# Cross attention in steps of two pairs, its mask added to the scores by VectorE

## The chip, the cores and the metric

One core of a Trainium2 chip runs the whole program in one launch. The metric is device time in microseconds (us). TensorE (PE; PEld is its weight load) multiplies matrices into PSUM, eight banks of 512 fp32 numbers for each of 128 partitions; VectorE (DVE) and ScalarE (ACT) read and write PSUM and SBUF; GpSimd (POOL) works on SBUF only; SyncE (SP) issues transfers. Each engine runs its own list of instructions in order and waits on semaphores for the others.

## The reference

```python
# x = ctx: 64 sequences of 64 tokens of 128 numbers; latents = layer_norm(x): the same count
xn, ln = layer_norm(ctx, g_media, b_media), layer_norm(latents, g_latent, b_latent)
q = heads(ln @ Wq) * 64 ** -0.5                  # 16 heads of 64
k, v = heads(concat([xn, ln]) @ Wkv)             # 128 keys for each sequence
sim = where(mask of the first 64 keys, -max, q @ k.T)
x = x + tanh(g_xattn) * ((softmax(sim) @ v) @ Wout + bout)
x = x + tanh(g_ffn) * two_layers(layer_norm(x))  # local attention with rotary positions, then a gated MLP
```

Everything is fp32. The change is in the first part, the cross attention, alone.

## The kernel before

**Folded weights.** The prologue transposes Wq, Wk and Wv and forms for each of the 16 heads one 128x128 matrix `Am` (Wq of the head times Wk transposed) and one matrix `Bm` (Wv times Wout). So the queries are the normalised latents times `Am`, scores are those queries against the normalised tokens themselves, and the output is the sum over heads of (probabilities times tokens) times `Bm`.

**Pairs and units.** Two sequences make a pair, 32 pairs in all. A pair is worked in four units of one sequence and eight heads; a unit's tile is 128 rows (two heads by 64 queries) by 4 groups by 128 keys, 512 columns, one PSUM bank. There are 128 units. Per unit the chain is: `scores` on PE (four fp32 matmuls, L466, and one bf16 matmul of ones against `mask_row` that adds the mask in the bank, L471); `softmax_first` on DVE (maximum L930, subtraction into SBUF L933); `exps` on ACT (one instruction of 512 columns, L746); `softmax_second` on DVE (sum L938, reciprocal L940); the product with the reciprocal on POOL (L1267); `probs_transposed` on PE (L456); the high part of the transposed probabilities on ACT (`PTh`, L737) and the low part on DVE (`PTl`, L969); `mixed` on PE, three fp32r matmuls of 512 columns on high and low parts (L482); a copy to `YT` on ACT (L753). Per pair there are also 16 `queries` matmuls (L448), 16 `cross_out` matmuls (L491), both plain fp32 of 128 columns, and small work: layer norm of the next tokens and of the result (`row_stats`, `second_variance`, `latents_rstd`, `normalise`, `x1_stats`, `x1_normalise` on DVE, powers and scalings on POOL).

**Order.** It is written out by hand. Each engine has a function `body` that lists its own steps; PE's runs the scores of unit n beside the transposes of unit n-3, the queries of the pair to come and the `mixed` of the pair before. Two banks take scores in turn: scores of unit n wait for the subtraction of unit n-2. A `Fori` loop repeats two pairs. After the last pair DVE signals `s_A`, upon which SP loads MLP weights and moves tiles, and the two layers (`att_loop`, `mlp_loop`) begin.

Of the kernel before, what the change touches and what calls it, by code (L numbers as in the profile page):

```python
# [7 lines left out]
u8 = mybir.dt.uint8  # L8
# [100 lines left out]
def build(nc, x, ctx_t, mask, g_x, g_f, wq, wkv, wout, bout, g_media, b_media, g_latent, b_latent,  # L109
# [4 lines left out]
    with stack:  # L114
# [5 lines left out]
        def sem(name):  # L120
# [14 lines left out]
        ones = sb("ones", [P, P], bf16)  # L135
        mask_row = sb("mask_row", [P, NB, SEQ], bf16)
# [27 lines left out]
        QP = sb("QP", [P, 2, 2, XH, SEQ])
        YT = sb("YT", [P, 2, XH, 2, SEQ])
# [8 lines left out]
        mask_u8 = YTf[0:1, 3 * XH * DH:3 * XH * DH + NB * SEQ // 4].bitcast(u8).rearrange("p (b s) -> p b s", s=SEQ)  # L174
# [8 lines left out]
        Wh = sb("Wh", [P, 3 * INNER], fp32r)  # L183
        Wl = sb("Wl", [P, 3 * INNER], fp32r)
# [44 lines left out]
        nTh = sb("nTh", [P, 512], fp32r)  # L229
        nTl = sb("nTl", [P, 512], fp32r)  # L230
# [3 lines left out]
        u = sb("u", [P, 2, 3, 512])  # L234
# [53 lines left out]
        def _(sp):  # L288
# [4 lines left out]
            sp.dma_start(XC[SEQ:P, 0:FIRST, :], x[0:FIRST].rearrange("b s d -> s b d")).then_inc(s_in[0], 16)  # L293
            sp.dma_start(Wout[:, :, :], wout.rearrange("(c p) o -> p c o", p=P)).then_inc(s_wo_, 16)
# [108 lines left out]
        def _(pe):  # L403
# [32 lines left out]
            def keys_transposed(t, par):  # L436
                pe.wait_ge(s_KN, t + 1)
                wait(pe, s_KTe, t)
                for b in range(2):
                    last = nc.tensor.transpose(bank[KT_BANK][:, b * KEYS:(b + 1) * KEYS],  # L440
                                               KN[:, par, b, :], ident[:, :])
                last.then_inc(s_KT, 1)

            def queries(t, par, c):
                pe.wait_ge(s_KTe, t + 1)
                wait(pe, s_Qe, 4 * t + c - 1)
                for i in range(4):
# [11 lines left out]
            def scores(t, par, uu):
                n, b, half = 4 * t + uu, uu // 2, uu % 2  # L460
                pe.wait_ge(s_Qe, 4 * t + 2 * half + 2)
                pe.wait_ge(s_KTe, t + 1)
                wait(pe, s_sub, n - 1)
                for i in range(4):
                    h = 8 * half + 2 * i
                    nc.tensor.matmul(bank[S_BANK[uu % 2]][:, i * P:(i + 1) * P], QP[:, par, b, h:h + 2, :],  # L466
                                     KT[:, par, b, :], start=(i == 0), stop=False, skip_group_check=True)

                m = mask_row[:, bass.ds(2 * t + b, 1), :].to_broadcast([P, 4, SEQ])
                sv = bank[S_BANK[uu % 2]][:, :].rearrange("p (a k) -> p a k", a=4)[:, :, 0:SEQ]  # L470
                nc.tensor.matmul(sv, ones[:, :], m,  # L471
                                 start=False, stop=True, skip_group_check=True).then_inc(s_S, 1)
# [13 lines left out]
            def cross_out(t, par, quarter):  # L486
                if quarter == 0:
                    pe.wait_ge(s_Ye, 4 * t + 4)
                    wait(pe, s_xa, t)
                for h in range(4 * quarter, 4 * quarter + 4):  # L490
# [914 lines left out]
```

## Time and profile before

| | |
|---|---|
| median of 3 runs | 1218.87 us (1216.74 to 1224.81) |
| the profiled execution | 1211.18 us, span 1209.4 us |
| cross attention in the span | the first product with a reciprocal at 39.04 us, the last at 545.35 us |
| granted TensorE clock, mean | 0.984 |

A page of the profile gives the busy time of each engine. The rows used below are its groups of instructions by line with the mean duration of one, sums by stretch of time, and the timeline, where each row has the start, the duration, engine, line and tile, and in brackets the idle time before it and who ended that. Instructions of one engine overlap at their ends, so the next start, not the duration, tells what one costs its engine. L numbers are lines of the kernel before.

### The profile page before, as it was taken

How to read it: one execution, taken by the hardware profiler on the slowest of the kernel's cores; microseconds unless marked ns; L12 is line 12 of the kernel's file. 1: busy time of each engine (PE TensorE's matmuls, PEld its weight loads, DVE VectorE, ACT ScalarE, POOL GpSimd, SP SyncE). 2: the span in 40 equal slices, each digit the busy share in tenths (PEclk: the TensorE clock that was granted, in tenths of full speed). 3: DMA queues.
4: the chain of work that ended last, by engine and by line, in shares of the span. 5: the costliest groups of instructions: out<-in, count | busy, mean ns of one | idle time of the engine just before them, and what ended most of it. 6: DMA issues, size and time to landing. Idle time of an engine off the chain costs nothing.

```text
span 1209.4 us, 32596 instructions
## 1 busy us (share of the span) xinstructions
PE 1124.5 (93%) x11224; PEld 984.4 (81%) x11224; DVE 1018.3 (84%) x2256; ACT 672.0 (56%) x1315; POOL 730.1 (60%) x920
## 2 busy tenths in 40 slices
PE   6899999999999999997899999979959999999797
PEld 5799999999999999995787777757747777777586
DVE  3899999999999999985888888848758888888596
ACT  2555555555555655553666666733336666666432
POOL 4455445555545555545888888831248888888234
PEclk8999999999999999998999999989989999999999
DMA  9300000000001000001111111100011111111001
GB/s 214 81 2 0 0 0 0 0 0 0 0 0 41 0 0 0 2 1 30 30 28 29 28 27 27 23 24 28 1 37 29 30 26 30 27 27 22 6 18 53
DMA packets 75045, 27.88 MB, mean 23 GB/s; under 512 B 56883, under 2 KB 72925, under 8 KB 74846
## 3 DMA queue, kind: packets, MB, share of 16 engines
q1 hardware_dynamic: 73244, 26.53, 9.7%
q8 instruction: 41, 0.67, 0.2%
q10 hardware_dynamic: 1730, 0.43, 0.2%
q14 instruction: 30, 0.25, 0.1%
HBM read 12.30 MB, written 2.10 MB: 12 GB/s over the span
## 4 chain that ended last, share of the span: by engine, by line
PE 70%; DVE 17%; issue 7%; ACT 2%; POOL 1%; DMA 1%; DVEq 1%; ACTq 0%; SPq 0%; POOLq 0%
PE bank L562 9%; PE bank L491 7%; PE bank L448 6%; PE bank L609 5%; PE bank L466 5%; PE bank L645 5%; PE bank L569 5%; PE bank L592 4%; PE bank L482 4%; PE bank L577 3%; PE bank L585 3%; PE bank L456 3%; PE bank L551 3%; DVE Pr L933 3%; DVE mx L930 2%
## 5 line engine op out<-in xcount | busy, mean ns | idle before, releaser
L1267 POOL TENSOR_TENSOR Pr<-Pr,rc 128x512 f32<-128x512 f32 x128 | 133.1, 1040 | 219.1 <-DVE rc L940 219.1
L737 ACT ACTIVATE PTh<-bank 128x512 fp32r<-128x512 f32 x128 | 76.4, 597 | 171.8 <-PE bank L456 171.8
L491 PE MATMUL bank<-Bm,YT 128*128 128x128 f32 x1024 | 137.5, 278 | 5.8 <-ACT YT L753 4.6
L466 PEld LDWEIGHTS bank<-KT,QP 128*128 128x128 f32 x1024 | 133.6, 191 | 10.8
L448 PE MATMUL bank<-KT,Am 128*128 128x128 f32 x1024 | 136.7, 278 | 0.5 <-ACT KT L726 0.5
L491 PEld LDWEIGHTS bank<-Bm,YT 128*128 128x128 f32 x1024 | 124.3, 192 | 13.9 <-ACT YT L753 12.5
L466 PE MATMUL bank<-KT,QP 128*128 128x128 f32 x1024 | 134.9, 275 | 0.0
L448 PEld LDWEIGHTS bank<-KT,Am 128*128 128x128 f32 x1024 | 126.0, 194 | 0.9 <-ACT KT L726 0.9
L746 ACT ACTIVATE Pr<-Pr 128x512 f32<-128x512 f32 x128 | 80.6, 629 | 47.8 <-DVE Pr L933 45.5
L795 ACT ACTIVATE Pf<-Pf 128x512 f32<-128x512 f32 x64 | 40.4, 631 | 116.1 <-DVE Pf L1054 116.1
L930 DVE TENSOR_REDUCE mx<-bank 128x4 f32<-128x512 f32 x128 | 87.8, 686 | 18.0 <-PE bank L471 13.6
L1290 POOL TENSOR_TENSOR XC<-XC 128x512 f32<-128x512 f32 x64 | 80.9, 1278 | 30.3 <-DVE XC L1042 29.5
L933 DVE TENSOR_TENSOR Pr<-bank,mx 128x512 f32<-128x512 f32 x128 | 88.5, 691 | 10.8
L969 DVE TENSOR_TENSOR PTl<-bank,PTh 128x512 fp32r<-128x512 f32 x128 | 87.1, 680 | 4.4 <-ACT PTh L737 4.0
L938 DVE TENSOR_REDUCE sm<-Pr 128x4 f32<-128x512 f32 x128 | 86.4, 675 | 0.0
L1042 DVE TENSOR_TENSOR QP<-bank,RT 128x1024 f32<-128x1024 f32 x64 | 77.7, 1220 | 9.5 <-PE bank L562 6.9
L1290 POOL TENSOR_TENSOR qr<-QP 128x512 f32<-128x512 f32 x64 | 81.0, 1280 | 3.8 <-DVE QP L1042 3.3
L1042 DVE TENSOR_TENSOR XC<-bank,RT 128x1024 f32<-128x1024 f32 x64 | 77.7, 1219 | 6.4 <-PE bank L562 4.1
L456 PE MATMUL bank<-ident,Pr 128*128 128x128 f32 x512 | 77.3, 273 | 2.5 <-DVE PTl L969 1.7
L1071 DVE TENSOR_REDUCE ssc<-XC 128x16 f32<-128x1024 f32 x64 | 77.3, 1208 | 0.0
L732 ACT ACTIVATE QP<-bank 128x512 f32<-128x512 f32 x128 | 74.7, 584 | 4.0 <-PE bank L448 4.0
L753 ACT ACTIVATE YT<-bank 128x512 f32<-128x512 f32 x128 | 75.9, 593 | 1.6 <-PE bank L482 1.1
(174 smaller groups left out, 3150.1 us busy)
## 6 DMA issues: line engine op xcount, KB each, us to landing
VX<-V SPq DMA_DIRECT2D x128, 64.0 KB, 2.2
yc<-XC SPq DMA_DIRECT2D x64, 32.0 KB
yc<-XC SPq DMA_DIRECT2D x128, 15.8 KB
XC<-in_ctx SPq DMA_DIRECT2D x1, 1664.0 KB, 20.9
XC<-in_x SPq DMA_DIRECT2D x1, 1664.0 KB, 24.1
out<-XC SPq DMA_DIRECT2D x3, 512.0 KB, 3.2
QP<-in_L_xattn_Wkv SPq DMA_DIRECT2D x1, 1024.0 KB, 7.8
XC<-in_L_ffn_wqkv SPq DMA_DIRECT2D x2, 512.0 KB, 3.8
```

The costliest lines, as they stand in the source:

```text
L448: last = nc.tensor.matmul(bank[Q_BANK[c % 2]][:, i * P:(i + 1) * P], Am[:, 4 * c + i, :], KT[:, par, :, SEQ:KEYS], start=True, stop=True)
L456: last = nc.tensor.transpose(bank[PT_BANK][:, i * P:(i + 1) * P], Pr[:, uu, i, :], ident[:, :])
L466: nc.tensor.matmul(bank[S_BANK[uu % 2]][:, i * P:(i + 1) * P], QP[:, par, b, h:h + 2, :], KT[:, par, b, :], start=(i == 0), stop=False, sk ...
L491: last = nc.tensor.matmul(bank[OUT_BANK][:, 0:DIM], YT[:, par, h, :, :], Bm[:, h, :], start=(h == 0), stop=(h == XH - 1))
L562: last = nc.tensor.matmul(bank[w][:, :], l[:, p, :], r[:, w * 512:(w + 1) * 512], start=(k == 0), stop=(k == 2))
L930: dve.tensor_reduce(mx[:, uu, :], sv, AX.X, ALU.max).then_inc(s_max, 1)
L933: dve.tensor_tensor(Pr[:, uu, :, :], sv, mx[:, uu, :, None].to_broadcast([P, 4, KEYS]), ALU.subtract).then_inc(s_sub, 1)
L938: dve.tensor_reduce(sm[:, uu, :], Pr[:, uu, :, :], AX.X, ALU.add).then_inc(s_sum, 1)
L969: dve.tensor_tensor(PTl[:, uu % 2, :], bank[PT_BANK][:, :], PTh[:, uu % 2, :].bitcast(fp32), ALU.subtract).then_inc(s_PTl, 1)
L1042: return dve.tensor_tensor(rab[p][:, w, :, :, :], src[:, None, :, :].to_broadcast([P, 2, FH, DH]), RT[:, w, :, None, :].to_broadcast([P, 2 ...
L1267: pool.tensor_tensor(Pr[:, uu, :, :], Pr[:, uu, :, :], rc[:, uu, :, None].to_broadcast([P, 4, KEYS]), ALU.mult).then_inc(s_pn, 1)
L1290: last = pool.tensor_tensor(qr[p][:, w, :, :].rearrange("p h (s d) -> p h s d", s=2), cos, sin, ALU.add)
```

## The change

The units stay what they are, 128 of one sequence and eight heads, but a step now has two pairs, four sequences: eight units, first heads 0 to 7 of the four sequences, then heads 8 to 15. What changes in each:

- **Queries**: 256 columns (four sequences of latents) instead of 128, as three fp32r matmuls per head (high by high, high by low, low by high) instead of one fp32 matmul. The latents' high part is a second ACT copy out of the transposes' bank (`KLh`), the low part a DVE subtraction (`latents_low`). `Am` is kept as `Ah` and `Al`, with the scale of the scores in it.
- **Output**: also three fp32r matmuls of 256 columns per head, transposed (`Bh`, `Bl` stationary; `Yh`, `Yl` moving). ACT still copies each unit's mixed keys (`Yh`); a DVE subtraction per unit is new (`mixed_low`). Once a step DVE copies the sum out (`cross_outT`), PE transposes it back (`out_transposed`, two matmuls), DVE adds both pairs.
- **Mask**: SP loads it to all 128 partitions, POOL scales it into `mask_add`, DVE adds it to the scores in their bank (64 of each 128 columns). The bf16 matmul and `mask_row` go.
- **Softmax**: DVE writes the negated maximum; ACT reads the scores from their bank in four instructions of 128 columns, each with its own maximum as bias and with its sum to `sm`. The DVE subtraction and the DVE sum go. A bank of scores is now free when the exponentials are through.

```diff
@@ mask
-            act.dma_start(mask_u8[:, :, :], mask[None, :, :]).then_inc(s_msk, 16)
-            pool.memset(mask_row[:, :, :], 0.0).then_inc(s_mr, 1)
-            pool.tensor_scalar(mask_row[0:1, :, :], mask_u8[:, :, :], NEG, 0.0, ALU.mult, ALU.add).then_inc(s_mr, 1)
+            sp.dma_start(mask_u8[:, :, :], mask[None, :, :].to_broadcast([P, NB, SEQ])).then_inc(s_msk, 16)
             sp.dma_start(Wout[:, :, :], wout.rearrange("(c p) o -> p c o", p=P)).then_inc(s_wo_, 16)
...
             rows_rstd2(2, 0)
+            pool.wait_ge(s_msk, 16)
+            pool.tensor_scalar(mask_add[:, :, :], mask_u8[:, :, :], NEG, 0.0, ALU.mult, ALU.add).then_inc(s_mr, 1)
+            keys_low(0, 0, 0)
+            scale_keys(2, 0)
+            rows_rstd(3, 1)
+            rows_rstd2(3, 1)
@@ PE
+            def queries(q, c, hh, sp2, lats, bk, free):
+                for i in range(2):
+                    for k, (l, r) in enumerate(((Ah, KLh), (Ah, KLl), (Al, KLh))):
+                        last = nc.tensor.matmul(bank[bk][:, i * 256:(i + 1) * 256],
+                                                l[:, 8 * hh + 2 * c + i, :], r[:, sp2, :, :],
+                                                start=(k == 0), stop=(k == 2))
+            def scores(s, sp2, u):
+                wait(pe, s_exp, n - 1)
...
+            def cross_out(m, s, hh, c):
+                if c == 0:
+                    pe.wait_ge(s_Yl, m + 4)
+                for h in (2 * c, 2 * c + 1):
+                    for k, (l, r) in enumerate(((Bh, Yh), (Bh, Yl), (Bl, Yh))):
+                        last = nc.tensor.matmul(bank[OUT_BANK][:, 0:256], l[:, 8 * hh + h, :], r[:, hh, h, :],
...
@@ ACT
+            def exps(n, u4):
+                act.wait_ge(s_max, n + 1)
+                wait(act, s_PT, n - 3)
+                sv = bank[S_BANK[u4 % 2]][:, :].rearrange("p (h k) -> p h k", h=4)
+                for i in range(4):
+                    last = act.activation(Pr[:, u4, i, :], sv[:, i, :], ACT.Exp, bias=mx[:, u4, i:i + 1],
+                                          accum_out=sm[:, u4, i:i + 1])
+                last.then_inc(s_exp, 1)
...
@@ DVE
-                dve.tensor_reduce(mx[:, uu, :], sv, AX.X, ALU.max).then_inc(s_max, 1)
-                dve.tensor_tensor(Pr[:, uu, :, :], sv, mx[:, uu, :, None].to_broadcast([P, 4, KEYS]),
-                                  ALU.subtract).then_inc(s_sub, 1)
+                dve.tensor_tensor(sv[:, :, 0:SEQ], sv[:, :, 0:SEQ],
+                                  mask_add[:, bass.ds(4 * s + uu, 1), :].to_broadcast([P, 4, SEQ]),
+                                  ALU.add).then_inc(s_masked, 1)
+                dve.wait_ge(s_masked, n + 1)
+                dve.tensor_reduce(mx[:, uu, :], sv, AX.X, ALU.max, negate=True).then_inc(s_max, 1)
             def softmax_second(n, uu):
                 dve.wait_ge(s_exp, n + 1)
-                dve.tensor_reduce(sm[:, uu, :], Pr[:, uu, :, :], AX.X, ALU.add).then_inc(s_sum, 1)
+            def body(s, sp2):
+                for u in range(8):
+                    n, hh, b4, t = 8 * s + u, u // 4, u % 4, 2 * s + u // 4
+                    if valid(n - 4, UNITS):
+                        probsT_split(n - 4, u % 2)
+                    if u == 0 and valid(s - 2, SUPER):
+                        cross_outT(s - 2)
+                    if b4 == 3 and valid(t + 3, pairs):
+                        latents_low(t + 3, (2 * sp2 + hh + 3) % 4, KT_BANK)
+                    if valid(n, UNITS):
+                        softmax_first(n, s, b4)
+                    if valid(n - 5, UNITS):
+                        mixed_low(n - 5, ((u - 5) % 8) // 4, (b4 + 3) % 4)
...
+                    if valid(n, UNITS):
+                        softmax_second(n, b4)
```

On **DVE**, inside the loop, one unit stood so (`mx` and `sm` are maxima and sums, `rc` reciprocals, `bank` PSUM):

```order
L930 TENSOR_REDUCE mx<-bank 128x4 [waits scores]
L933 TENSOR_TENSOR Pr<-bank,mx 128x512 [waits probs_transposed,maxima]
L938 TENSOR_REDUCE sm<-Pr 128x4 [waits exps]
L940 RECIPROCAL rc<-sm 128x4 [waits sums]
L969 TENSOR_TENSOR PTl<-bank,PTh 128x512 [waits mixed_keys,probsT_in_sbuf]
```

Its sum and reciprocal were those of the unit before. Now a unit reads (here the third of a step, and the split that opens the fourth):

```order
L1009 TENSOR_TENSOR PTl<-bank,PTh 128x512 [waits mixed_keys,probsT_in_sbuf]
L951 REGISTER_ALU
L953 ISA [waits scores]
L953 TENSOR_TENSOR bank<-bank,mask_add 128x4x64
L957 TENSOR_REDUCE mx<-bank 128x4 [waits scores_masked]
L986 TENSOR_TENSOR Yl<-bank,Yh 128x8x64 [waits mixed_keys_high]
L961 RECIPROCAL rc<-sm 128x4 [waits exps_and_sums]
L1009 TENSOR_TENSOR PTl<-bank,PTh 128x512 [waits mixed_keys,probsT_in_sbuf]
L979 TENSOR_TENSOR KLl<-bank,KLh 128x128 [waits keysT_in_sbuf]
```

The reciprocal is that of the same unit, so DVE waits for ACT's exponentials between L986 and L961, and then for `PTh` before L1009. The third step has no small work in between; the others have theirs between L986 and L961.

On **ACT**, inside the loop, a unit before:

```order
L737 ACTIVATE PTh<-bank 128x512 [waits mixed_keys,probs_transposed]
L746 ACTIVATE Pr<-Pr 128x512 [waits shifted]
L729 REGISTER_ALU
L732 ACTIVATE QP<-bank 128x2x256 [waits scores,queries]
L753 ACTIVATE YT<-bank 128x8x64 [waits cross_out,mixed_keys]
```

and now:

```order
L748 ACTIVATE QP<-bank 128x4x128 [waits scores,queries]
L765 ACTIVATE Pr,sm<-bank,mx 128x128 [waits probs_transposed,negative_maxima]
L765 ACTIVATE Pr,sm<-bank,mx 128x128 x3
L753 ACTIVATE PTh<-bank 128x512 [waits mixed_keys,probs_transposed]
L773 ACTIVATE Yh<-bank 128x8x64 [waits cross_out_parts,mixed_keys]
```

The exponentials have moved ahead of `PTh`, which stood first in a unit; `PTh` is what DVE's next split waits for.

## Rows read from the trace of the kernel before

**Rows 1.** Sums by stretch: start:end, length, busy us of engines (instructions), PEclk, DMA share, GB/s.

```profile
200.00:300.00 100.00, 99.14 (x796) 93.84 (x796) 93.39 (x239) 57.75 (x111) 53.42 (x69) 1.00 0.00 0
```

**Rows 2.** Timeline of PE through one unit: start, duration, line, tile, count.

```profile
243.82 0.60 PE L456 MATMUL bank<-ident,Pr 128*128 128x128 f32 x4
244.26 1.06 PE L448 MATMUL bank<-KT,Am 128*128 128x128 f32 x8
245.07 0.47 PE L482 MATMUL bank<-PTh,KXh 128*128 128x512 f32 x1
...
245.85 1.05 PE L466 MATMUL bank<-KT,QP 128*128 128x128 f32 x8
246.74 0.27 PE L471 MATMUL bank<-mask_row,ones 128*128 x1
246.85 1.06 PE L491 MATMUL bank<-Bm,YT 128*128 128x128 f32 x8
247.74 0.49 PE L456 MATMUL bank<-ident,Pr 128*128 128x128 f32 x3
```

**Rows 3.** Timeline of POOL: two products with reciprocals, eight units apart.

```profile
241.68 1.04 POOL L1267 TENSOR_TENSOR Pr<-Pr,rc 128x512 f32<-128x512 f32 x1 [2.17 <-DVE rc L940]
...
274.37 1.04 POOL L1267 TENSOR_TENSOR Pr<-Pr,rc 128x512 f32<-128x512 f32 x1 [2.17 <-DVE rc L940]
```

**Rows 4.** Timeline of DVE through one unit.

```profile
244.18 0.68 DVE L930 TENSOR_REDUCE mx<-bank 128x4 f32<-128x512 f32 x1
244.99 0.69 DVE L933 TENSOR_TENSOR Pr<-bank,mx 128x512 f32<-128x512 f32 x1
245.59 0.67 DVE L938 TENSOR_REDUCE sm<-Pr 128x4 f32<-128x512 f32 x1
246.30 0.18 DVE L940 RECIPROCAL rc<-sm 128x4 f32<-128x4 f32 x1
246.40 0.68 DVE L969 TENSOR_TENSOR PTl<-bank,PTh 128x512 fp32r<-128x512 f32 x1
```

**Rows 5.** Timeline of ACT: a unit, and the exponentials of the next.

```profile
240.54 0.60 ACT L737 ACTIVATE PTh<-bank 128x512 fp32r<-128x512 f32 x1 [1.38 <-PE bank L456]
241.03 0.62 ACT L746 ACTIVATE Pr<-Pr 128x512 f32<-128x512 f32 x1
...
245.71 0.63 ACT L746 ACTIVATE Pr<-Pr 128x512 f32<-128x512 f32 x1 [0.65 <-DVE Pr L933]
```

**Rows 6.** Groups by line and shape, whole span: count | busy us, mean ns of one | idle before.

```profile
L753 ACT ACTIVATE YT<-bank 128x512 f32<-128x512 f32 x128 | 75.9, 593 | 1.6 <-PE bank L482 1.1
L854 ACT ACTIVATE QP<-bank,b1g 128x512 f32<-128x512 f32 x32 | 22.0, 689 | 68.6 <-PE bank L645 68.6
L828 ACT ACTIVATE hTh<-bank 128x128 fp32r<-128x128 f32 x64 | 17.7, 277 | 19.3 <-PE bank L616 15.0
L821 ACT ACTIVATE rl<-ss 128x16 f32<-128x16 f32 x64 | 13.3, 208 | 5.2 <-DVE ss L1073 5.2
L1083 DVE TENSOR_TENSOR hTl<-bank,hTh 128x128 fp32r<-128x128 f32 x64 | 18.6, 291 | 20.0 <-ACT hTh L828 17.7 <-issue 2.3
```

**Rows 7.** Timeline of the prologue: the mask's scaling, the second products, the first probabilities.

```profile
4.67 3.59 POOL L1236 TENSOR_SCALAR mask_row<-YT 1x4096 bf16<-1x4096 uint8 x1
19.14 5.32 PE L433 MATMUL bank<-QP,YT 64*128 64x128 f32 x32 [1.53 <-DMA QP<-in_L_xattn_Wout]
25.91 0.69 POOL L1196 TENSOR_TENSOR R<-V,mhb 128x2 f32<-128x2 f32 x1 [1.39 <-DVE V L911]
39.04 1.04 POOL L1267 TENSOR_TENSOR Pr<-Pr,rc 128x512 f32<-128x512 f32 x1 [1.92 <-DVE rc L940]
```

**Rows 8.** Page, what the DMA engines moved in each of 40 slices of the span.

```profile
GB/s 214 81 2 0 0 0 0 0 0 0 0 0 41 0 0 0 2 1 30 30 28 29 28 27 27 23 24 28 1 37 29 30 26 30 27 27 22 6 18 53
```

**Rows 9.** Timeline of the end of the cross attention: the last output and its normalisation.

```profile
552.80 3.84 PE L491 MATMUL bank<-Bm,YT 128*128 128x128 f32 x32 [0.69 <-ACT YT L753]
...
558.43 0.35 DVE L962 TENSOR_SCALAR XC<-X,MX,RX 128x128 f32<-128x128 f32 x1 [0.65 <-POOL RX L1220]
```

More of the change, by code:

```diff
@@ L455, in probs_transposed @@
                 for i in range(4):
-                    last = nc.tensor.transpose(bank[PT_BANK][:, i * P:(i + 1) * P], Pr[:, uu, i, :], ident[:, :])
+                    last = nc.tensor.transpose(bank[PT_BANK][:, i * P:(i + 1) * P], Pr[:, u4, i, :], ident[:, :])
                 last.then_inc(s_PT, 1)
[L459 to L463, printed above, removed]
-                for i in range(4):
[L465 to L472, printed above, removed]
@@ L484, in mixed @@
                 last.then_inc(s_Y, 1)
[L486 to L490, printed above, removed]
-                    last = nc.tensor.matmul(bank[OUT_BANK][:, 0:DIM], YT[:, par, h, :, :], Bm[:, h, :],
-                                            start=(h == 0), stop=(h == XH - 1))
-                if quarter == 3:
-                    last.then_inc(s_OUT, 1)
@@ new lines, in out_transposed @@
+            def out_transposed(s):
+                pe.wait_ge(s_oT, s + 1)
+                pe.wait_ge(s_KLl, min(2 * s + 8, pairs) if isinstance(s, int) else 2 * s + 8)
+                for i in range(2):
+                    last = nc.tensor.transpose(bank[KT_BANK][:, 256 + i * P:256 + (i + 1) * P],
+                                               outT[:, i * P:(i + 1) * P], ident[:, :])
+                last.then_inc(s_oTT, 1)
+            pe.wait_ge(s_av, 4)
+            keys_transposed(0, 0, 0, 0, 0)
@@ L536, in att_tile @@
+            body(0, 0)
+            body(1, 1)
+            with pe.Fori(1, SUPER // 2 - 1) as k:
+                body(k * 2, 0)
+                body(k * 2 + 1, 1)
+            for s in range(SUPER - 2, SUPER + 2):
+                body(s, s % 2)
             def att_tile(need, t, s4):
@@ L1029, in _ @@
             dve.wait_ge(s_xp, 16)
-            body(2)
-            with dve.Fori(2, pairs // 2 - 2) as k:
-                body(k * 2)
-            body(pairs - 4)
-            body(pairs - 2)
-            body(pairs)
-            body(pairs + 2)
+            body(2, 0)
+            body(3, 1)
+            with dve.Fori(2, SUPER // 2 - 1) as k:
+                body(k * 2, 0)
+                body(k * 2 + 1, 1)
+            for s in range(SUPER - 2, SUPER + 2):
+                body(s, s % 2)
```

448 lines of the change are left out of this document (237 added, 211 removed).

## The prediction, made before the changed kernel ran

> **What bounds the kernel now.** I read the sums by stretch first. In the middle of the cross attention PE is busy for 99.1 of 100 us at full clock, DVE for 93.4, ACT for 57.8, POOL for 53.4 [rows 1]. Then the timeline of PE, from start to start [rows 2]: four transposes 0.44 us, the eight records of four fp32 scores 0.89, the bf16 mask matmul of 256 columns 0.11, the output 0.89; queries and the three fp32r matmuls together 1.59, of which 0.89 are queries by the other two fp32 groups, so 0.70 are the three fp32r ones, 0.23 for each 512 columns. That is 3.92 us a unit, and two transposes of keys per pair at 0.11 add 0.06: 3.98. Eight units lie 32.69 us apart [rows 3], so a unit takes 4.09. PE's own list sets the pace, with 0.11 us of waits. At 24.5 units in 100 us DVE works 3.82 us a unit, ACT 2.36: DVE is close behind. The chain of one unit (scores, maximum, exponentials, transposes, split) is longer than 4 us, but before it was spread over two steps, so nobody waited for all of it at once.
>
> **PE.** The queries and the output leave (0.89 each), and the mask (0.11). Twelve fp32r matmuls of 256 columns come. The trace has none of that shape: below, half of a 512-column one gives 0.12 us, and the bf16 one of 256 columns 0.11; above, a whole one, 0.23, if the weights of each can't be loaded behind so short a matmul. I take 0.12, since the fp32 groups load weights for every record and still start one each 0.11 us [rows 2]. Two transposes per step of eight units add 0.03. PE then needs 3.98 - 1.89 + 1.44 + 0.03 = 3.56 us a unit; at the upper end 4.88.
>
> **DVE.** Out: the subtraction (0.69 long, the next starts after 0.60) and the sum (0.67) [rows 4], 1.27 of engine time. In: the mask's addition of 256 columns, between the 128-column subtraction at 0.29 [rows 6] and the 512-column one at 0.69 [rows 4], on the line between them 0.42; `mixed_low`, of the shape of the split, 0.68 less the 0.09 that the next one overlaps, 0.60; per pair a 128-column subtraction (0.20 of engine time, 0.05 a unit) and per eight units a copy of 256 columns (0.05). So 3.82 - 1.27 + 1.12 = 3.67 us.
>
> **ACT.** Out: the exponentials of 512 columns (0.5 of engine time). In: four of 128 columns from PSUM. One such copy takes 0.277, a bias from a tile adds 0.096 (0.689 against 0.593) [rows 6]: 0.37, and the next starts 0.11 before its end, as in [rows 5]. Without a price for the sums the four take 3 x 0.26 + 0.37 = 1.16 us. The trace shows no such sum. At least it is free; at most each is one more whole small instruction, 0.21 [rows 6], and the four take 2.0. I take a small instruction's time less the overlap, 0.10 each: E = 1.56 us. ACT then needs some 3.4 us a unit.
>
> By shares alone every engine is now below 4.09 us, and DVE's 3.67 over some 120 units at the steady pace would give 50 us back. I do not forecast that, because of what waits for what.
>
> **The new loop.** DVE runs in order: split, mask addition, maximum, `mixed_low`, small work, reciprocal, next split. The next split needs `PTh`, which ACT makes behind the exponentials of the unit whose maximum DVE has just found. So one turn goes: split 0.59, mask addition 0.42 and 0.04 until its own result can be read (the gap between sum and reciprocal [rows 4]), maximum 0.68, 0.03 to ACT [rows 4, 5], E, `PTh` to its end 0.49 (it starts 0.11 early), 0.03 to DVE. That is L = 2.28 + E = 3.84 us, while PE is not in it. Before, DVE read the sum of the unit before and ACT made `PTh` ahead of the exponentials, so no such turn was closed in one unit.
>
> A step takes the longer of L and of DVE's work in it, and what is lost is not caught up. Eight steps hold 8 x 3.67 = 29.4 us of DVE work, unevenly. The third has no small work: 0.59 + 0.46 + 0.60 + 0.60 + 0.10 = 2.35, so 1.5 us are lost; the seventh has one `x1_stats`, some 0.7, and loses 0.8. In the fourth and eighth DVE asks for `KLh` right behind its split, some 1.1 us after the exponentials end; ACT gets to it after `PTh`, `Yh`, `KT` and `KLh`, some 1.5 us after: 0.4 lost twice. The others lie between 3.7 and 4.3, and the lighter ones lose 0.2 in all. Sum 32.7 us, 4.09 a unit: what PE takes now. The steady part changes by nothing, and each 0.1 us in L is worth up to 12 us, 1% of the kernel.
>
> **Prologue.** SP loads half a megabyte of mask in front of Wout: at 214 GB/s [rows 8] 2.4 us, and the second products wait for Wout [rows 7], so they begin at 21.5 instead of 19.14 and end at 26.9. DVE then has the last low parts of `Bm` (1.3), PE the transposes and ACT and DVE the first latents (2.0), until 30.2. Only then comes `second_variance` of the third pair, POOL's power for it (at 25.91 before), and behind that the scaling of the mask, 3.59 us, which before lay at 4.67 beside the loads [rows 7]. Behind it POOL has `keys_low`, `scale_keys` and a power (four of 0.7), for which DVE waits in front of its loop: first mask addition near 38.9, first product with a reciprocal near 41.7 instead of 39.04: 2.7 us late. Nothing covers that.
>
> **End.** Half of the output is already summed: 24 narrow matmuls, 2.9 us, against 3.84 [rows 9]. But ahead of them stands one more subtraction (0.68), behind them a copy and two transposes with handoffs (0.8), one more addition, `x1_stats` and normalisation (1.4): 2 us more until SP is let go. The two layers stay as they are.
>
> **Sum.** 1211.2 + 0 + 2.7 + 2 = 1216 us on the scale of the profiled execution. The median of the runs lies 7.7 us above that execution, so I say **1224 us**. About 1%, 12 us, is what a measurement of this kernel can tell from no change.
>
> **Rivals.**
> 1. *The sums are free and the gain comes through (chance 0.22).* E = 1.16, L = 3.44: the third and seventh steps cost 0.8 us less and the light ones nothing, 3.96 a unit; if `KLh` is in time too, 3.86. 120 units give 16 to 28 us, less the 4.7 at both ends: 1200 to 1213 us. For it: every engine's share falls. Against: a sum has to be written by something. The Trainium skill's page ScalarE: Activation LUTs (What ACT_TABLE_LOAD costs) gives an ACTIVATE with a pointer bias 280 ns and 0.833 ns per column, the next one 93 ns early, and no charge for an accumulator; by it E would be an estimated 1.27 and this case the one. Its terms agree with the rows (0.096 for the bias, 0.11 of overlap); the accumulator no run here shows.
> 2. *The exponentials become the bound (0.25).* Each sum costs a whole instruction, E = 2.0, L = 4.28: all eight steps take 4.3 or more, 35.2 us, 4.40 a unit. 37 us and the ends: 1261 us. It decides from E = 1.75 on, where L passes most steps' DVE work. For it: ACT stands inside the loop twice. On the vector engine, says the skill's page VectorE: DVE Perf Modes (Two Vector instructions with no wait between them), an accumulator output is a second instruction; whether ScalarE's is one, no run here shows.
> 3. *The narrow matmuls cost as much as wide ones (0.05).* PE at up to 4.88 a unit: 95 us more, 1320. Against it: the fp32 records hide their weights at 0.11.
>
> The forecast itself has 0.48, with 1211 to 1237 as its own range: `mixed_low` or the mask's addition 0.1 us dearer or cheaper moves it so far.
>
> **Numbers.** The range reaches down into the first rival and up into the second: 1203 to 1257. Faster by over 1% (below 1207): most of the first rival, 0.19. Slower by over 1% (above 1231): the second and third and the upper end of the forecast, 0.36. Within: 0.45.
>
> **What would show it.** Right: DVE waits for ACT's `exps` ahead of the reciprocal in the third and seventh step of eight and for `PTh` ahead of the split; PE waits for the split ahead of its transposes and falls to some 88% busy; eight products on POOL lie near 32.7 us apart; the first one near 41.7. Wrong: four exponentials that take 1.2 us or 2.0 from the first start to the last end; narrow matmuls that start more than 0.13 apart; a mask addition far from 0.42, which stands in the loop; a clock below 1.00 while PE waits; or PE still above 97%, which would mean that the loop isn't what ends the waits.

## The result, and the profile after

The changed kernel takes 1222.5 us (median of 20 runs), the kernel before 1215.1 beside it: ratio 1.0052, 95% interval 1.0029 to 1.0075. I had said 1224. The profiled executions lie 11.1 us apart (1211.2 and 1222.2). Each stretch below runs from one row to another of the two traces; the forecast of each is set beside it.

| stretch | before | after | change | forecast |
|---|---|---|---|---|
| start to first product with a reciprocal | 39.04 | 43.67 | +4.6 | +2.7 |
| first to last of the 128 products | 506.3 | 507.2 | +0.9 | 0 |
| last product to last normalisation | 13.4 | 17.2 | +3.7 | +2 |
| the two layers | 650.6 | 652.4 | +1.8 | 0 |

The sums by stretch of the changed kernel, with the columns of [rows 1]: the second products, the first queries, and the middle.

```profile
22.30:28.80 6.50, 6.46 (x33) 6.27 (x33) 5.28 (x14) 1.79 (x3) 2.28 (x5) 0.50 1.16 203
31.70:37.00 5.30, 5.25 (x24) 5.19 (x24) 4.59 (x7) 1.79 (x3) 4.59 (x3) 0.50 0.88 170
...
200.00:300.00 100.00, 91.85 (x684) 83.20 (x682) 82.93 (x250) 79.86 (x292) 52.50 (x68) 1.00 0.00 0
```

In the middle PE falls from 99 to 92% and DVE from 93 to 83%, ACT rises from 58 to 80%: no engine is full, and yet the pace is what it was. The timeline of POOL of the changed kernel, two products eight units apart, answers to [rows 3]:

```profile
251.08 1.04 POOL L1331 TENSOR_TENSOR Pr<-Pr,rc 128x512 f32<-128x512 f32 x1 [2.37 <-DVE rc L961]
...
283.38 1.04 POOL L1331 TENSOR_TENSOR Pr<-Pr,rc 128x512 f32<-128x512 f32 x1 [2.37 <-DVE rc L961]
```

32.30 us for eight, where before took 32.69. From the 41st to the 105th product it is 4.036 us a unit (before 4.086); this **pace** is used for all runs below. What DVE waits for in the same 100 us (us in total, times, longest):

```profile
DVE rc L961 <- ACT Pr L765: 6.3, 12, 1.0
DVE PTl L1009 <- ACT PTh L753: 5.3, 16, 0.5
DVE KLl L979 <- ACT KLh L742: 1.4, 6, 0.2
```

Those are the waits of the loop that I had described. PE's waits ahead of its transposes in the same 100 us:

```profile
PE bank L467 <- POOL Pr L1331: 2.6, 3, 1.1
PE bank L467 <- DVE PTl L1009: 2.2, 3, 0.8
```

All six are the wait for the split that I had forecast. Where the view names POOL, the product that ended last is that of a later unit than the one that PE transposes; in each of the six the split has ended 0.06 to 0.15 us before. Near the end of the cross attention, where the steps hold little small work, one turn of it stands bare. The timeline of all engines of the changed kernel (start, duration, engine, line; in brackets the idle time before and who ended it):

```profile
547.26 0.69 DVE L1009 TENSOR_TENSOR PTl<-bank,PTh 128x512 fp32r<-128x512 f32 x1 [0.31 <-ACT PTh L753]
547.87 0.42 DVE L953 TENSOR_TENSOR bank<-bank,mask_add 128x256 f32<-128x256 f32 x1
...
548.33 0.69 DVE L957 TENSOR_REDUCE mx<-bank 128x4 f32<-128x512 f32 x1
...
549.05 0.37 ACT L765 ACTIVATE Pr<-bank,mx 128x128 f32<-128x128 f32 x1 [1.34 <-DVE mx L957]
...
549.32 0.19 ACT L765 ACTIVATION_READ_ACCUMULATOR Pr<-bank,mx 128x1 f32 x1
...
549.41 0.36 ACT L765 ACTIVATE Pr<-bank,mx 128x128 f32<-128x128 f32 x1
...
550.34 0.21 ACT L765 ACTIVATION_READ_ACCUMULATOR Pr<-bank,mx 128x1 f32 x1
...
550.44 0.61 ACT L753 ACTIVATE PTh<-bank 128x512 fp32r<-128x512 f32 x1
...
551.08 0.69 DVE L1009 TENSOR_TENSOR PTl<-bank,PTh 128x512 fp32r<-128x512 f32 x1 [0.31 <-ACT PTh L753]
```

Read it downwards: split, mask addition, maximum, exponentials, `PTh`, next split. Each starts within 0.04 us of the end of the one ahead or overlaps it, and from split to split it is 3.82 us; I had worked out 3.84. ACT idles 1.34 us ahead of its exponentials, DVE 0.31 ahead of the split: two engines wait for each other in turns. The exponentials take 1.50 us from 549.05 to 550.55; each has a second instruction behind it that reads the sum, and one with its sum takes 0.34 to 0.36 from start to start.

The start and the end. First the timelines of PE, POOL and DVE of the changed kernel in the prologue, against [rows 7], then its last normalisation, against [rows 9]:

```profile
22.34 6.48 PE L440 MATMUL bank<-QP,YT 64*128 64x128 f32 x32 [4.63 <-DMA QP<-in_L_xattn_Wout]
...
33.03 3.60 POOL L1308 TENSOR_SCALAR mask_add<-YT 128x4096 bf16<-128x4096 uint8 x1
33.17 4.35 DVE L946 TENSOR_SCALAR XN<-XC,MX,R 128x128 f32<-128x128 f32 x2
...
37.61 0.72 POOL L1265 TENSOR_TENSOR KN<-XN,G 128x256 f32<-128x256 f32 x1 [0.17 <-DVE XN L946]
...
39.27 0.41 PE L448 MATMUL bank<-ident,KN 128*128 128x128 f32 x2 [2.03 <-POOL KN L1268]
...
40.68 0.43 DVE L953 TENSOR_TENSOR bank<-bank,mask_add 128x256 f32<-128x256 f32 x1
...
43.67 1.04 POOL L1331 TENSOR_TENSOR Pr<-Pr,rc 128x512 f32<-128x512 f32 x1 [1.81 <-DVE rc L961]
...
567.67 0.34 DVE L1002 TENSOR_SCALAR XC<-X,MX,RX 128x128 f32<-128x128 f32 x1 [0.28 <-POOL RX L1283]
```

Wout lands 3.2 us later than before (22.34 against 19.14), the second products take 6.5 us, the mask's scaling stands on POOL ahead of the third pair's keys, and PE has that pair's transposes ahead of its first scores.

### The profile page after: what moved, and what is told of

It reads as the page before. It is cut to its first block, busy times and chain, and to the rows that moved or that the text cites. A ratio compares the mean times of both kernels' runs of the same rounds, so it can differ in the third digit from the quotient of the medians.

```text
span 1220.4 us, 32058 instructions
## 1 busy us (share of the span) xinstructions
PE 1093.1 (90%) x10616; PEld 934.2 (77%) x10616; DVE 972.6 (80%) x2307; ACT 788.5 (65%) x2247; POOL 726.1 (59%) x919
## 4 chain that ended last, share of the span: by engine, by line
PE 48%; DVE 21%; ACT 17%; issue 9%; DMA 1%; POOL 1%; SPq 0%; DVEq 0%; ACTq 0%; POOLq 0%
ACT Pr L765 9%; PE bank L574 9%; DVE mx L957 6%; PE bank L621 5%; PE bank L657 5%; PE bank L581 4%; PE bank L604 4%; ACT PTh L753 4%; DVE bank L953 4%; PE bank L589 3%; PE bank L597 3%; PE bank L563 3%; DVE PTl L1009 2%; PE bank L672 2%; PE bank L498 2%
## 5 line engine op out<-in xcount | busy, mean ns | idle before, releaser
L765 ACT ACTIVATE Pr<-bank,mx 128x128 f32<-128x128 f32 x512 | 181.0, 366 | 76.7 <-DVE mx L957 76.4
L476 PEld LDWEIGHTS bank<-KT,QP 128*128 128x128 f32 x1024 | 127.4, 194 | 1.9 <-ACT Pr L765 1.2
L1009 DVE TENSOR_TENSOR PTl<-bank,PTh 128x512 fp32r<-128x512 f32 x128 | 88.1, 688 | 31.4 <-ACT PTh L753 30.5
L765 ACT ACTIVATION_READ_ACCUMULATOR Pr<-bank,mx 128x1 f32 x512 | 104.1, 203 | 0.0
L574 PE MATMUL bank<-Whl,hTh 128*128 128x512 f32 x256 | 91.4, 440 | 14.1 <-DVE hTl L1146 14.1
L467 PEld LDWEIGHTS bank<-ident,Pr 128*128 128x128 f32 x512 | 55.0, 141 | 49.2 <-POOL Pr L1331 26.9
L986 DVE TENSOR_TENSOR Yl<-bank,Yh 128x512 fp32r<-128x512 f32 x128 | 87.1, 680 | 1.0 <-ACT Yh L773 1.0
L458 PE MATMUL bank<-KLh,Ah 128*128 128x256 f32 x256 | 84.0, 328 | 1.9 <-DVE KLl L979 1.9
L498 PE MATMUL bank<-Yh,Bh 128*128 128x256 f32 x256 | 75.6, 295 | 10.5 <-DVE Yl L986 10.2
L877 ACT ACTIVATE QP<-bank,b1g 128x512 f32<-128x512 f32 (+1 forms) x48 | 32.9, 686 | 75.8 <-PE bank L657 75.8
L773 ACT ACTIVATE Yh<-bank 128x512 fp32r<-128x512 f32 x128 | 79.1, 618 | 1.3 <-PE bank L487 1.1
```

Of the source, the lines that this page charges most:

```text
L476: last = nc.tensor.matmul(bank[S_BANK[u % 2]][:, i * P:(i + 1) * P], QP[:, hh, b4, 2 * i:2 * i + 2, :], KT[:, 2 * sp2 + b4 // 2, b4 % 2, : ...
L498: last = nc.tensor.matmul(bank[OUT_BANK][:, 0:256], l[:, 8 * hh + h, :], r[:, hh, h, :], start=(hh == 0 and h == 0 and k == 0), stop=(hh = ...
L574: last = nc.tensor.matmul(bank[w][:, :], l[:, p, :], r[:, w * 512:(w + 1) * 512], start=(k == 0), stop=(k == 2))
L765: last = act.activation(Pr[:, u4, i, :], sv[:, i, :], ACT.Exp, bias=mx[:, u4, i:i + 1], accum_out=sm[:, u4, i:i + 1])
L986: dve.tensor_tensor(Yl[:, hh, :, c], src, Yh[:, hh, :, c].bitcast(fp32), ALU.subtract).then_inc(s_Yl, 1)
L1009: dve.tensor_tensor(PTl[:, uu % 2, :], bank[PT_BANK][:, :], PTh[:, uu % 2, :].bitcast(fp32), ALU.subtract).then_inc(s_PTl, 1)
```

## The experiments

**The theory**: the pace is set by a closed turn through DVE and ACT (split, mask addition, maximum, exponentials, `PTh`), together with the uneven small work on DVE. **Its rivals**: PE's list, or the busy time of DVE or of ACT. All kernels are edits of the changed one. The table has the medians, the ratio to the kernel before in the same series, and from the profiles the pace and each engine's busy time a unit (over the same 64 units).

| run | us | ratio (95%) | pace | PE | DVE | ACT |
|---|---|---|---|---|---|---|
| before | 1215.1 | | 4.09 | 4.05 | 3.81 | 2.34 |
| changed | 1222.5 | 1.005 (1.003-1.008) | 4.04 | 3.74 | 3.36 | 3.23 |
| e1 mask on PE | 1183.3 | 0.969 (0.963-0.975) | 3.74 | 3.71 | 2.97 | 3.19 |
| e2 no sums | 1189.4 | 0.974 (0.968-0.980) | 3.81 | 3.68 | 3.32 | 2.89 |
| e3 `PTh` first | 1200.2 | 0.983 (0.976-0.990) | 3.89 | 3.70 | 3.34 | 3.26 |
| e4 more on PE | 1224.3 | 1.006 (1.002-1.010) | 4.06 | 3.89 | 3.37 | 3.24 |
| e5 mask scaled early | 1219.3 | 1.002 (0.999-1.004) | 4.04 | 3.74 | 3.36 | 3.24 |
| e6 loop open | 1212.6 | 0.997 (0.993-1.000) | 4.07 | 3.73 | 3.62 | 3.27 |
| e7 open, mask on PE | 1176.7 | 0.968 (0.963-0.973) | 3.73 | 3.71 | 3.17 | 3.18 |
| e9 one exponential | 1319.6 | 1.085 (1.080-1.090) | 4.91 | 3.88 | 4.59 | 2.39 |
| e10 `KLl` later | 1195.6 | 0.982 (0.976-0.987) | 3.92 | 3.67 | 3.56 | 3.22 |
| e11 reciprocal behind split | 1184.7 | 0.974 (0.969-0.980) | 3.76 | 3.64 | 3.29 | 3.23 |
| e12 open in order | 1168.8 | 0.961 (0.957-0.965) | 3.69 | 3.62 | 3.30 | 3.19 |
| e13 same, mask on PE | 1165.3 | 0.958 (0.954-0.963) | 3.65 | 3.65 | 2.98 | 3.16 |

### Out of the turn, into PE's list (e1, e4)

```diff
-    last = nc.tensor.matmul(..., start=True, stop=True)
-last.then_inc(s_S, 1)
+    nc.tensor.matmul(..., start=(i == 0), stop=False, skip_group_check=True)
...
+nc.tensor.matmul(sv, identb[:, :], m, start=False, stop=True, skip_group_check=True).then_inc(s_S, 1)
...
-dve.tensor_tensor(sv[:, :, 0:SEQ], sv[:, :, 0:SEQ], mask_add..., ALU.add).then_inc(s_masked, 1)
-dve.wait_ge(s_masked, n + 1)
```

> The changed kernel (median 1222.5 us, 4.03 us a unit in the steady part, 3.81 where no small work stands on DVE) with the mask added by PE: a bf16 matmul of the identity and the spread mask of 256 columns behind the scores, no addition on DVE. Closed loop (mine): the addition stands in it with 0.46 us, so the lightest steps fall from 3.81 to 3.35 us; PE's list grows by 0.11 to about 3.67 a unit and takes over, so some 3.7 a unit, 40 us less: 1182 us (1170 to 1192). Rival A, PE's list still sets the pace: 0.11 more a unit, 14 us more, 1236. Rival B, ACT's four exponentials set the pace by ACT's share alone: no change, 1222.

1183.3, as expected. In the units without small work the products lie 3.35 us apart, not 3.81: the 0.46 has gone from the turn in full, although 0.11 more stands on PE's list.

e4 goes the other way and adds only to PE:

```diff
 for i in range(2):
+    nc.tensor.matmul(bank[bk][:, i * 256:(i + 1) * 256], Ah[:, 8 * hh + 2 * c + i, :],
+                     KLh[:, sp2, :, :], start=True, stop=True)
     for k, (l, r) in enumerate(((Ah, KLh), (Ah, KLl), (Al, KLh))):
```

> The changed kernel with two more narrow matmuls on PE in every unit (the first product of each group of queries is made twice, the second time over the first): 0.24 us more on PE's list, 3.56 to 3.80 a unit. Closed loop (mine): PE waits 0.3 us and more a unit, so the steady part stays within 0.05 us a unit and the whole within 8 us: 1225 us (1221 to 1231). Rival, PE's list paces: 0.24 for each of 124 units, 30 us more, 1252.

1224.3: 0.24 us more a unit on PE cost 0.025 in the pace. PE's list does not set it.

### The price of the sums (e2)

```diff
-act.activation(Pr[:, u4, i, :], ..., bias=mx[:, u4, i:i + 1], accum_out=sm[:, u4, i:i + 1])
+act.activation(Pr[:, u4, i, :], ..., bias=mx[:, u4, i:i + 1])
+dve.memset(sm[:, :, :], 1.0)
```

> The changed kernel with the four exponentials without their sums; the sums are left out altogether (a tile of ones stands for them, so the probabilities are not normalised). It measures what a sum costs ACT. Closed loop (mine): the four exponentials go from 1.50 to 1.16 us, the lightest steps from 3.81 to about 3.47; steps with much small work on DVE stay, so the steady pace falls from 4.03 to between 3.7 and 3.85: 1195 us (1185 to 1205). Rival A, the sums are free beside the next exponentials: no change, 1222. Rival B, DVE's busy time alone sets the pace: no change, 1222.

1189.4. The bare turn goes from 3.81 to 3.45: 0.36 for four sums, 0.09 each. DVE works as much as in the changed kernel (3.32 against 3.36), so DVE's busy time isn't what set the pace.

### Opening the turn (e3, e6, e7)

```diff
+probsT_out(n - 3, (u - 3) % 2)
 exps(n, b4)
-probsT_out(n - 3, (u - 3) % 2)
```

> The changed kernel with one thing moved on ACT: the copy of the transposed probabilities of three units before (PTh) ahead of the four exponentials and not behind them. Closed loop (mine): the turn then ends with the exponentials and the reciprocal, without PTh: split 0.59, mask 0.46, maximum 0.68, 0.03, exponentials 1.50, reciprocal 0.10, so the lightest steps fall from 3.81 to 3.36 us, and DVE's own 3.67 a unit decides in the others: 3.75 to 3.85 a unit, 1198 us (1188 to 1208). Rival A, the loop is not what ends the waits, DVE's or PE's work is: no change, 1222. Rival B, ACT now waits for PE's transposes, which stand behind the scores and queries on PE, so the exponentials start later than the maximum allows: 0.2 to 0.3 us more a unit, 1250.

1200.2, as expected, with DVE and ACT as busy as in the changed kernel (3.34 and 3.26 against 3.36 and 3.23): the order alone gave the gain, so neither engine's busy time had set the pace. But the bare turn is 3.61, not 3.36. The timelines of PE, ACT and DVE of e3 in such a step:

```profile
518.83 0.68 DVE L1009 TENSOR_TENSOR PTl<-bank,PTh 128x512 fp32r<-128x512 f32 x1
...
519.65 0.63 PE L467 MATMUL bank<-ident,Pr 128*128 128x128 f32 x4 [0.16 <-DVE PTl L1009]
...
520.31 0.60 ACT L753 ACTIVATE PTh<-bank 128x512 fp32r<-128x512 f32 x1 [1.13 <-PE bank L467]
...
520.81 0.36 ACT L765 ACTIVATE Pr<-bank,mx 128x128 f32<-128x128 f32 x1
...
522.34 0.18 DVE L961 RECIPROCAL rc<-sm 128x4 f32<-128x4 f32 x1 [0.44 <-ACT Pr L765]
522.44 0.68 DVE L1009 TENSOR_TENSOR PTl<-bank,PTh 128x512 fp32r<-128x512 f32 x1
```

A second turn has come out from behind the first: split, PE's transposes (one bank for them, so they wait for the split), `PTh`, exponentials, reciprocal, and behind the reciprocal the next split. Part of my rival B was right. So e6 also moves the reciprocal on DVE from the end of its step to behind the maximum of the next:

```diff
 softmax_first(n, s, b4)
+softmax_second(n - 1, (b4 - 1) % 4)
...
-softmax_second(n, b4)
```

> The changed kernel with PTh ahead of the exponentials on ACT, and the reciprocal of a unit moved on DVE from the end of its own step to behind the maximum of the next. The mask is still added by DVE. The probs-first run left a turn of 3.61 us (reciprocal, split, PE's transposes 0.8, PTh 0.5, exponentials 1.5), since the split stood behind the reciprocal. Closed loop (mine): now no turn goes through the exponentials, and PE's list of 3.56 to 3.6 a unit sets the pace: 0.42 less for each of 124 units, 1171 us (1162 to 1182). Rival A, DVE's work of 3.67 a unit by my forecast sets it: 3.75, 1188. Rival B, the later reciprocal makes the products on POOL and the transposes late and nothing is won over the probs-first run: 1200.

1212.6: my expectation failed. Rival B came nearer, but its reason isn't seen: PE's waits ahead of the transposes from 200 to 300 us all name the split, none POOL's product. The turn through `PTh` and the reciprocal is open, yet the pace is 4.07, slower than e3. Two things stand out. DVE's busy time has gone up to 3.62 without an instruction added. And in the fourth and eighth step DVE still waits for ACT within a step: `KLl`, ahead of the mask addition, for `KLh`, which ACT makes behind the exponentials of the unit before (us in total, times, longest):

```profile
DVE KLl L979 <- ACT KLh L742: 6.7, 6, 1.4
```

With the same edit and the mask on PE (e7 is e6 with the diff of e1):

> As the loop-open run, and the mask is added by PE (bf16, 256 columns) and not by DVE. With the loop closed that was worth 39 us. Closed loop (mine): with the loop open the addition on DVE stands in nobody's way, and the 0.11 us on PE's list count in full: 3.72 a unit as in the mask-on-PE run, so 10 to 14 us more than the loop-open run, about 1183 us (1176 to 1190). Rival, DVE's work sets the pace: at least as fast as the loop-open run, 1165 to 1171.

1176.7: 36 us less than e6 where I had expected 12 more. In e6 DVE works or waits for `KLh` in 95 of 100 us (88.7 and 6.7), so the addition counted there again. That DVE paced e6 is argued from these two numbers, not shown by itself.

### Why e6 was slow (e10, e11)

e10 is e6 with `KLl` behind the maximum (first diff), e11 is e6 with the reciprocal right behind the split (second):

```diff
-latents_low(t + 3, (2 * sp2 + hh + 3) % 4, KT_BANK)
 softmax_first(n, s, b4)
 softmax_second(n - 1, (b4 - 1) % 4)
+latents_low(t + 3, (2 * sp2 + hh + 3) % 4, KT_BANK)
```

```diff
 probsT_split(n - 4, u % 2)
+softmax_second(n - 1, (b4 - 1) % 4)
...
 softmax_first(n, s, b4)
-softmax_second(n - 1, (b4 - 1) % 4)
```

> The loop-open run came out at 1212 us where I had expected 1171: its steady part takes 4.07 us a unit. Its trace shows two things that could be it. One: in the fourth and eighth step of eight DVE waits in front of the mask addition for KLh (6.7 of 100 us, 0.27 a unit). Two: the earlier reciprocal lets POOL's product (1.04 us) run beside DVE's small instructions in SBUF, which then take 0.5 us longer (0.64 and 0.70 for 0.15 and 0.18). This run is the loop-open one with KLl moved on DVE behind the mask addition and the maximum, so that only the first goes away. If the wait for KLh is a loss of its own: 3.80 a unit, 33 us less than the loop-open run, 1180 us (1172 to 1192). Rival: the time goes to the next wait, since the long steps of 4.2 to 4.4 us set PE's and ACT's place for the short ones: 4.0 to 4.07, 1205 to 1212.

> The loop-open run with the reciprocal of the unit before moved once more, from behind the maximum to right behind the split, so that POOL's product runs beside DVE's mask addition and maximum, which read PSUM, and not beside the small instructions in SBUF. KLl stays where it was. If that meeting is the loss: DVE's busy time falls from 3.6 to 3.35 us a unit as in the changed kernel, the long steps from 4.3 to 3.9, and the steady part from 4.07 to about 3.8: 1180 us (1172 to 1192). Rival A: only the wait for KLh counts, 4.0 to 4.07: 1205 to 1212. Rival B: the reciprocal now waits for the exponentials behind the split and closes a turn again (reciprocal, mask 0.46, maximum 0.68, exponentials 1.5, of 2.8 us only): it is shorter than PE's list, so no price; were it longer, 3.85 and more.

e10 lands between its two cases: 3.92. DVE's wait for `KLh`, 6.7 us in 100, is gone, but 4.5 come back as a wait of the mask addition for PE's scores. e11 comes out as expected, 1184.7; its wait for `KLh` falls too, to 4.4 us in 100, so not all of the 28 us is the meeting's. Groups by line and shape on DVE, 200 to 300 us (count | busy us, mean ns of one | idle before); e6:

```profile
L925 DVE TENSOR_SCALAR V<-MX 128x2 f32<-128x2 f32 x7 | 4.9, 703 | 0.2
L938 DVE TENSOR_TENSOR R<-R 64x2 f32<-64x2 f32 x6 | 3.7, 615 | 0.2
L930 DVE TENSOR_TENSOR V<-R 128x2 f32<-128x2 f32 x6 | 2.4, 394 | 0.0
```

and e11:

```profile
L925 DVE TENSOR_SCALAR V<-MX 128x2 f32<-128x2 f32 x7 | 1.2, 169 | 0.2
L938 DVE TENSOR_TENSOR R<-R 64x2 f32<-64x2 f32 x7 | 1.1, 163 | 0.2
L930 DVE TENSOR_TENSOR V<-R 128x2 f32<-128x2 f32 x6 | 0.9, 150 | 0.0
```

The same instructions on two columns take up to four times as long in e6. The timeline of POOL and DVE of e6 shows what they meet:

```profile
233.15 0.74 POOL L1268 TENSOR_TENSOR KN<-KN,Bt 128x256 f32<-128x256 f32 x1
233.18 0.73 DVE L925 TENSOR_SCALAR V<-MX 128x2 f32<-128x2 f32 x1
...
239.82 1.04 POOL L1331 TENSOR_TENSOR Pr<-Pr,rc 128x512 f32<-128x512 f32 x1 [1.94 <-DVE rc L961]
...
240.23 0.64 DVE L930 TENSOR_TENSOR V<-R 128x2 f32<-128x2 f32 x1
```

Of these 19 instructions 16 take 0.53 us or more, and each of the 16 ends within 0.04 us of the end of a POOL instruction that it meets. It is not always the product that a reciprocal just ahead has released (L930, half of L938): L925 meets POOL's work on the keys (L1268) that stands behind the product, and the other half of L938 the low part of the keys (L1273). Released behind the split, the product runs beside mask addition and maximum, which read PSUM; these keep their 0.42 and 0.69 us.

### The prologue, and all together (e5, e12, e13)

```diff
+pool.wait_ge(s_msk, 16)
+pool.tensor_scalar(mask_add[:, :, :], mask_u8[:, :, :], NEG, 0.0, ALU.mult, ALU.add).then_inc(s_mr, 1)
 rows_rstd2(2, 0)
-pool.wait_ge(s_msk, 16)
-pool.tensor_scalar(mask_add[:, :, :], ...
```

> The changed kernel with the scaling of the mask on POOL moved ahead of the power of the third pair, into the 7.4 us in which POOL waits for DVE. The steady part must stay at 4.03 us a unit. My account of the prologue: the scaling (3.60 us) stands ahead of the scaled keys of the third pair, whose transposes PE has ahead of its first scores (39.5); with it gone from there PE's 24 products for the first queries (to 36.8) and their copies (to 37.9) are what is late, the first mask addition comes near 38.7 and the first product with a reciprocal near 41.7 instead of 43.67: 2 us less, 1220.5 us. Rival A: DVE's low parts of the output weights are now held up beside the scaling, as the normalisation of the third pair was (3.54 and 0.90 us where it takes 0.30): the first product stays at 43 or later, 1222.5. Rival B: the scaling was no link of the chain: first product at 43.67.

The first product comes at 40.63 instead of 43.67. Of these 3.0 us 1.1 are Wout's, which landed earlier in that execution (second products at 21.21); the other 1.9 are the scaling's, as expected. In the three kernels with the scaling moved (e5, e12, e13) the first product comes 12.4 to 12.9 us after the end of the second products, in the ten with it in its old place 14.9 to 16.7. The time, 1219.3, can't be told from the changed kernel's by these intervals. DVE's low parts beside the scaling kept their 0.69 us (rival A falls).

e12 has the moves of e3, e11, e10 and e5 together, with the mask on DVE; e13 is e12 with the diff of e1.

> The changed kernel with four moves and nothing added or taken out: PTh ahead of the exponentials on ACT; the reciprocal right behind the next split on DVE; KLl behind the maximum on DVE; the scaling of the mask on POOL ahead of the third pair's power. The mask is added by DVE. Closed loop (mine): no turn and no wait for KLh is left, DVE works 3.35 us a unit, ACT some 3.1, so PE's list of 3.6 sets the pace: 3.62 a unit, 0.41 less for each of 124 units, and 3 us less in the prologue: 1168 us (1160 to 1178), below the run with the loop open and the mask on PE (1177). Rival: the mask addition on DVE remains in the way (some step of DVE's is longer than PE's list and is not made up later): 3.73 or more, 1180 and more.

> The open-in-order kernel (1168.8 us, 3.69 us a unit) with the mask added by PE and not by DVE: the same edit that was worth 39 us to the changed kernel, where the addition stood in a closed turn. Closed loop (mine): with no turn closed only PE's list counts, and it grows by 0.11 to the 3.73 of the other two runs with the mask on PE: 0.04 to 0.05 more for each of 124 units, 5 us more, 1174 us (1168 to 1180). Rival: DVE's long steps (4.4 us) still cost the open kernel something that the addition's 0.46 us would give back: 3.60 to 3.65 a unit, 1158 to 1164.

e12 takes 1168.8 us, 0.961 of the kernel before (0.957 to 0.965), with the arithmetic of the changed kernel and nothing but order altered. But PE isn't full there (97.8 of 100 us). e13 is the one whose PE waits for nothing; its sums from 200 to 300 us:

```profile
200.00:300.00 100.00, 100.00 (x789) 95.59 (x789) 81.78 (x248) 86.38 (x321) 59.41 (x76) 1.00 0.00 0
```

The time, 1165.3, is below my range and just above the rival's. I had expected 3.73 and found 3.65: the 3.73 of e1 and e7, at 99.3 and 99.4% busy, was not PE's list. The rival's pace was right. The times of e12 and e13 have overlapping intervals; the paces, of one execution each, say that the addition on DVE still costs 0.04 us a unit more than on PE.

## Why the prediction was right, point by point

- **PE's list** (3.56 us): right. The narrow matmuls start 0.12 us apart; e13, bound by PE, takes 3.65 with 0.11 of mask in it, so 3.54 without. The busy share fell to 92% and not to the 88% that I had named as a sign.
- **DVE's work** (3.67): the pieces were right (mask addition 0.42, `mixed_low` 0.68 long), the sum too high: DVE is busy for 3.36. Small instructions in SBUF became shorter, as between e6 and e11 and for the same reason: before, they met POOL's products. Groups on DVE from 200 to 300 us, the kernel before:

```profile
L907 DVE TENSOR_TENSOR V<-R 128x2 f32<-128x2 f32 x7 | 4.1, 582 | 0.0
L915 DVE TENSOR_TENSOR R<-R 64x2 f32<-64x2 f32 x6 | 2.8, 470 | 0.2
```

and the same two in the changed kernel:

```profile
L938 DVE TENSOR_TENSOR R<-R 64x2 f32<-64x2 f32 x7 | 1.1, 157 | 0.2
...
L930 DVE TENSOR_TENSOR V<-R 128x2 f32<-128x2 f32 x6 | 0.9, 151 | 0.0
```

- **E** (1.56 with 0.10 a sum): 1.50 and 0.09, by trace and by e2. Both rivals that hung on it fall. By the Trainium skill's page ScalarE: Activation LUTs (What ACT_TABLE_LOAD costs) E would have been an estimated 1.27, without a charge for a sum; the measurements decide, 1.50 with the sums and 1.14 without them (e2).
- **The turn L** (3.84): 3.82 bare; e1 and e2 shorten it by just the piece that each takes out.
- **Eight steps** (32.7): 32.2 to 32.3, of two errors that cancel. By its gaps DVE waits 4.5 us in eight steps (units 49 to 56), not 3.3: 0.97 in the third (I said 1.5), 0.35 in the seventh (0.8), 0.24 for each `KLh` (0.4); but where I had 0.2 in all for the rest there are 0.31 to 0.40 for `PTh` in five steps and 0.76 for the exponentials in the fourth and eighth together, and 0.26 ahead of a normalisation. Its work is 27.7, not 29.4.
- **Prologue** (+2.7): +4.6. From the end of the second products to the first product it is 14.85 us, where I had 14.8. Mis-sized was what stands ahead: they began at 22.34, not 21.5, and took 6.5 us, not 5.4. Their granted clock was 0.50, the 1.2 GHz level, after PE had idled for 4.63 us; the first queries ran at 0.50 too. Before, after 1.53 us of idling, it was 0.62 over the second products. Why they took 6.5 stays open: they take 6.47 or 6.48 us in all twelve edits too, after 1.4 to 5.5 us of idling, and in four of these the profile shows 1.00 for that stretch. That the stretch behind them fits is in part luck, since it spreads from 14.9 to 16.7 among the kernels with the scaling in its old place.
- **End** (+2): +3.7. I had priced the last products and left out that three transposes, each behind the split ahead of it, follow the last exponentials; before, the first of those three began 1.5 us ahead of the last product's end.
- **Layers** (0): +1.8, which says nothing: in the profiles of the twelve edits they take 649.4 to 660.7 us.
- **From profile to median** (+7.7): +0.3 (1222.2 against 1222.5). Over 20 runs the kernel before also lies only 3.9 us above its profiled execution. So the closeness of 1224 is luck: the sum was 6 us too low, the step to the median 7 us too high.
- **The first rival's time** was added up wrongly: 16 to 28 us less than 1224 is 1196 to 1208, not 1200 to 1213, since the 4.7 us at the two ends are in the 1224 already. The forecast doesn't rest on it.

The forecast that no gain would come was right in its mechanism, and e9 shows what the change did bring:

```diff
...
-for i in range(4):
-    last = act.activation(Pr[:, u4, i, :], sv[:, i, :], ACT.Exp, bias=mx..., accum_out=sm...)
+act.activation(Pr[:, u4, :, :], Pr[:, u4, :, :], ACT.Exp).then_inc(s_exp, 1)
...
+dve.tensor_tensor(Pr[:, uu, :, :], sv, mx[:, uu, :, None].to_broadcast([P, 4, KEYS]), ALU.add).then_inc(s_sub, 1)
...
+dve.tensor_reduce(sm[:, uu, :], Pr[:, uu, :, :], AX.X, ALU.add).then_inc(s_sum, 1)
```

> The changed kernel with one part undone: one exponential of 512 columns on ACT, with the subtraction into SBUF and the sum back on DVE (1.27 us of engine time more a unit there, 0.9 less on ACT); mask addition, narrow matmuls and order stay. Closed loop (mine): DVE's busy time goes from 3.35 to 4.6 us a unit and it stands in a turn of 0.59 + 0.46 + 0.68 + 0.60 + 0.5 + 0.5 + its other work; DVE paces with 4.6 to 4.8 a unit: 80 us more, 1300 us (1285 to 1320). Rival, the four exponentials with sums cost as much in the loop as they take off DVE: 4.1 a unit, 1230.

1319.6, at the upper end: DVE is busy for 4.59 of 4.91 us, and from 200 to 300 us it never waits for ACT. So with `mixed_low` and the mask addition, but without the new exponentials, DVE's own list would be the bound; the exponentials with sums took 97 us of that away. The order of the changed kernel kept back another 54 (the changed kernel against e12).

What stays open: the 0.15 us a unit that e12 takes above PE's 3.54 (DVE's steps of up to 4.38 us are a guess), what held e1 and e7 at 3.73, and how much of the end could be moved.

## What to carry to other kernels

When a change lowers every engine's share, follow the order of each queue once round before counting on the gain: a result that comes back to the same in-order queue within one step closes a turn, and the turn's length, not a share, is the pace. The same edit (the mask to PE) was worth 39 us with the turn closed and 3.5, within the intervals, with everything open (e12, e13); in e6, whose DVE was still in the way, it was worth 36. Where an instruction releases another engine's work matters too, as e11 shows: put it where the neighbours are instructions that this work does not hold up.

## What the runs showed of the hardware

- **POOL holds up some of DVE's instructions in SBUF, not those that read PSUM.** Beside the 3.60 us scaling on POOL two normalisations of 128x128, 0.60 us otherwise, took 4.35 (the first 3.54, up to the scaling's end). In e6 `tensor_tensor` with both inputs in SBUF and `tensor_scalar` on two columns took 0.53 to 0.74 us beside POOL and 0.15 to 0.17 alone. Not held up were the subtractions from PSUM in e5, 0.69 beside the same scaling, the mask addition and the maximum, and of those in SBUF the batch statistics, 0.27 to 0.29 beside POOL as alone. The Trainium skill's page SBUF — State Buffer (Who interferes with whom) says that a DVE instruction with two SBUF inputs contends with a POOL instruction that reads SBUF, that one in a two-port mode and POOL lock each other out for a whole instruction, and that one with at most one SBUF input outside those modes does not meet POOL: the trace agrees, as far as it shows; in which mode an instruction ran it does not show.
- **A sum of ScalarE's is a second instruction**, 0.20 us long in the record, but it costs the queue 0.09.
- **A PE shown at 99.3% busy was not at its list**: e1 took 3.74 us a unit, e13 3.65 with the same matmuls.
